# VectorE writes the rounded and the whole weights of two graph-attention layers, and three orders of work change

## What was changed

Stages 3 and 4: VectorE multiplies `e_ps` by `adj` twice, into `wts_hi` (rounded by its type) and into the ring's slot (whole); ScalarE's rounding stays in stage 2 alone. The weighing and adding are done for step p+1 rather than p+2, the exponential for p+2 rather than p+3, and VectorE's `result` goes behind the step's other work. The leaky step moves from VectorE to ScalarE, the last addition of stage 4 from VectorE to GpSimd. ScalarE's copies of transposed blocks go ahead of the evacuation (stages 2 and 3) or of the exponential (stage 1). In stage 1 VectorE's masking of the next step goes ahead of the group's closing work.

```diff
@@ -109,10 +109,10 @@
...
     "max_mm": each(GROUPS), "subbed": each(subtracted(PAIRS, True)), "subbed_dve": each(subtracted(PAIRS, False)), "exp_done": each(PAIRS), "weighed": {3: PAIRS, 4: PAIRS},
-    "summed": each(PAIRS), "acc_out": {2: GROUPS}, "hi_done": each(PAIRS), "lo_done": each(PAIRS),
-    "multiplied": each(PAIRS), "out_evac": each(GROUPS), "out_mm": each(NB), "x_done": {2: NB, 3: NB, 4: 2 * NB},
+    "summed": each(PAIRS), "acc_out": {2: GROUPS}, "hi_done": {2: PAIRS}, "lo_done": each(PAIRS),
+    "multiplied": each(PAIRS), "out_evac": each(GROUPS), "out_mm": each(NB), "x_done": each(NB), "added": {4: NB},
     "base_set": {2: GROUPS}, "var": {2: NB}, "rstd": {2: NB}, "shift": {2: NB},
-    "h_done": {2: NB, 3: NB}, "h_mm": {2: NB, 3: NB}, "h_out": {2: NB, 3: NB}, "chain": {},
+    "h_done": each(NB), "h_mm": {2: NB, 3: NB}, "h_out": {2: NB, 3: NB}, "chain": {},
 }
@@ -626,7 +626,7 @@
...
                 if n == 4:
-                    sp.wait_ge(*s.at("x_done", 2 * done_blocks(g, GB[g] - 1)))
+                    sp.wait_ge(*s.at("added", done_blocks(g, GB[g] - 1)))
                     sp.dma_start(several(out, g), x_g[:, 0:GB[g]]).then_inc(s["stored"], 16)
@@ -917,7 +917,7 @@
...
                 if kind == "out":
-                    pe.wait_ge(*s.at("x_done", (2 if n == 4 else 1) * (done_blocks(a, b) - 1) + 1))
+                    pe.wait_ge(*s.at("x_done", done_blocks(a, b)))
                 if kind == "h":
@@ -1266,6 +1266,8 @@
...
                     leaky_logit(p + 3)
+                if g >= 1 and 0 <= step - 10 < GB[g - 1]:
+                    turned_h_copy_1(g - 1, step - 10)
                 if 0 <= p + 2 < PAIRS:
@@ -1277,8 +1279,6 @@
...
                         normalised_1(g - 1, step - 8)
-                    if 0 <= step - 10 < GB[g - 1]:
-                        turned_h_copy_1(g - 1, step - 10)
             att_copy(GROUPS - 1)
@@ -1366,11 +1366,9 @@
...
             def hi_part(n, t):
-                s = layers[n]
-                if n == 2:
-                    act.wait_ge(*s.at("exp_done", t + 1))
-                else:
-                    act.wait_ge(*s.at("weighed", t + 1))
+
+                s = layers[n]
+                act.wait_ge(*s.at("exp_done", t + 1))
@@ -1398,6 +1396,12 @@
...
                                scale=stat_g[:, k, 9:10]).then_inc(s["h_done"], 1)
+
+            def leaky(n, g, k):
+
+                s = layers[n]
+                act.wait_ge(*s.at("x_done", done_blocks(g, k)))
+                act.activation(x_g[:, k, :], x_g[:, k, :], ACT.Prelu, alpha=0.01).then_inc(s["h_done"], 1)
@@ -1416,21 +1420,23 @@
...
                         sum_copy(g)
-                    if 0 <= p + 1 < PAIRS:
+                    if n == 2 and 0 <= p + 1 < PAIRS:
                         hi_part(n, p + 1)
+                    if n < 4 and g >= 1 and 0 <= step - H_STEP[n] - 1 < GB[g - 1]:
+                        turned_h_copy(n, g - 1, step - H_STEP[n] - 1)
                     if n > 2 and q < PAIRS:
                         evacuate(n, q)
+                    if n > 2 and g >= 1 and 0 <= step - 1 < GB[g - 1]:
+                        leaky(n, g - 1, step - 1)
                     if step == TOPS_AT + 1 and 0 <= g + 1 < GROUPS:
                         max_copy(n, g + 1)
-                    if 0 <= p + 3 < PAIRS:
-                        exponential(n, p + 3)
+                    if 0 <= p + (3 if n == 2 else 2) < PAIRS:
+                        exponential(n, p + (3 if n == 2 else 2))
                     if q % STEPS == STEPS - 1 and q // STEPS + 1 < GROUPS:
...
                             normalised(g - 1, step - 2)
-                        if n < 4 and 0 <= step - H_STEP[n] - 1 < GB[g - 1]:
-                            turned_h_copy(n, g - 1, step - H_STEP[n] - 1)
                 out_copy(n, GROUPS - 1)
@@ -1443,10 +1449,15 @@
...
                             normalised(GROUPS - 1, k)
+                    if n == 4 and g == 2:
+                        for k in range(GB[-1]):
+                            leaky(3, GROUPS - 1, k)
                     if n > 2 and g == 4:
...
                 attend(n)
+            for k in range(GB[-1]):
+                leaky(4, GROUPS - 1, k)
@@ -1729,6 +1740,8 @@
...
                 g, step = divmod(p, STEPS)
+                if p + 1 < PAIRS:
+                    attention(p + 1)
                 if g >= 1:
@@ -1742,8 +1755,6 @@
...
                         result_1(g - 1, step - 7)
-                if p + 1 < PAIRS:
-                    attention(p + 1)
                 if p >= 0:
@@ -1865,9 +1876,12 @@
...
                 dve.wait_ge(*s.at("exp_done", t + 1))
+
+                wait_past(dve, *s.at("multiplied", t - 1))
+                edges = adj_ring[:, t % ADJ_RING, :, 0:GW[t // STEPS]]
+                dve.tensor_tensor(wts_hi[:, t % 2, :, 0:GW[t // STEPS]], e_ps[:, :, 0:GW[t // STEPS]], edges, ALU.mult)
                 dve.tensor_tensor(slot_of(t), e_ps[:, :, 0:GW[t // STEPS]],
-                                  adj_ring[:, t % ADJ_RING, :, 0:GW[t // STEPS]], ALU.mult)\
-                   .then_inc(s["weighed"], 1)
+                                  edges, ALU.mult).then_inc(s["weighed"], 1)
@@ -1908,23 +1922,14 @@
...
                     dve.wait_ge(*s.at("base_in", 16 * (g + 1)))
-                per = 2 if n == 4 else 1
                 dve.scalar_tensor_tensor(out=x_k, in0=bank[:, 0:D], scalar=stat_g[:, k, 11:12], in1=x_k, op0=ALU.mult,
                                          op1=ALU.add).then_inc(s["x_done"], 1)
-                dve.wait_ge(*s.at("x_done", per * (done - 1) + 1))
                 if n == 2:
+                    dve.wait_ge(*s.at("x_done", done))
                     link(s, dve.bn_stats(stat_g[:, k, 0:6], x_k))
...
                        .then_inc(s["var"], 1)
-                    return
-                leaky = dve.scalar_tensor_tensor(out=x_k, in0=x_k, scalar=0.01, in1=x_k, op0=ALU.mult, op1=ALU.max)
-                if n == 3:
-                    leaky.then_inc(s["h_done"], 1)
-                    return
-                link(s, leaky)
-                dve.wait_ge(*s.at("extra_in", 16 * (g + 1)))
-                dve.tensor_tensor(x_k, x_k, h_g[:, k, :], ALU.add).then_inc(s["x_done"], 1)
@@ -1938,14 +1943,15 @@
...
                     q = p + LEAD
-                    if g >= 1:
+                    if n == 2 and g >= 1:
                         if 0 <= step - 1 < GB[g - 1]:
                             result(n, g - 1, step - 1)
-                        if n == 2 and 0 <= step - 2 < GB[g - 1]:
+                        if 0 <= step - 2 < GB[g - 1]:
                             shift(g - 1, step - 2)
-                    if n > 2 and 0 <= p + 2 < PAIRS:
-                        weigh(n, p + 2)
-                    if 0 <= p + 2 < PAIRS:
+                    if n > 2 and 0 <= p + 1 < PAIRS:
+                        weigh(n, p + 1)
+                        add_up(n, p + 1)
+                    if n == 2 and 0 <= p + 2 < PAIRS:
                         add_up(n, p + 2)
@@ -1961,6 +1967,8 @@
...
                         query_lo_part(n, q // STEPS + 1)
+                    if n > 2 and g >= 1 and step < GB[g - 1]:
+                        result(n, g - 1, step)
@@ -2083,7 +2091,7 @@
...
                 wide = GW[t // STEPS]
-                pool.wait_ge(*s.at("hi_done", t + 1))
+                pool.wait_ge(*s.at("hi_done" if n == 2 else "weighed", t + 1))
                 nc.gpsimd.tensor_tensor(wts_lo[:, t % 2, :, 0:wide], slot_of(t),
@@ -2100,6 +2108,13 @@
...
                   .then_inc(s["rstd"], 1)
+
+            def add_old(g, k):
+
+                s = layers[4]
+                pool.wait_ge(*s.at("h_done", done_blocks(g, k)))
+                pool.wait_ge(*s.at("extra_in", 16 * (g + 1)))
+                nc.gpsimd.tensor_tensor(x_g[:, k, :], x_g[:, k, :], h_g[:, k, :], ALU.add).then_inc(s["added"], 1)
@@ -2116,6 +2131,8 @@
...
                         subtract_top(n, p + 4)
+                    if n == 4 and g >= 1 and 0 <= step - 2 < GB[g - 1]:
+                        add_old(g - 1, step - 2)
                     if n == 2:
@@ -2128,6 +2145,8 @@
...
                         rstd_of(GROUPS - 1, k)
+            for k in range(GB[-1]):
+                add_old(GROUPS - 1, k)
```

## What the kernel has to compute

```python
# stage 1
e = jnp.where(adj_a != 0, jnp.exp(-jax.nn.leaky_relu(scores, 0.01)), 0.0)
attn = e / (jnp.sum(e, axis=1, keepdims=True) + 1e-05)
x_a = attn @ h
...
# stages 3 and 4: W_stack[0], W_stack[1]
def _gat_layer(x, W, adj):
    proj = x @ W
    Wh, Ws = jnp.split(proj, 2, axis=-1)
    scores = Wh @ Ws.T
    a = jax.nn.softmax(scores, axis=-1) * adj
    out = a @ Wh
    out = out + x
    return jax.nn.leaky_relu(out, NEG_SLOPE)
...
x = x + _L3_gnn_ref(h, adj, L3_gnn_W_stack)   # the old x is added after stage 4
```

## Where the time went without the edit

| | |
|---|---|
| median of three runs | 2916.88 us (2916.86 to 2919.37) |
| profiled execution | 2918.81 us, span 2917.0 us |
| busy share PE, DVE, ACT, POOL | 92%, 75%, 52%, 65% |
| steps of TensorE in stage 3: starts of successive matmuls | 2000.24, 2000.41, 2000.59, 2000.77 us |
| PE waits of over 1 us, 1800 to 2280 us (stage 3) | 13.4 for `wts_lo` (all of it in 2210 to 2300), 10.1 for `hto_g`, 4.3 for `x_g`, 1.8 for `out_t` |
| PE waits of over 1 us, 2450 to 2830 us (stage 4) | 14.0 for ACT `ring`, 9.2 for `x_g`, 1.1 for `wts_lo` |
| stage 1, 640 to 1150 us: busy shares | PE 45.78, DVE 37.48, ACT 25.52, POOL 30.99 us of 51 (means of ten stretches) |
| 2880 to 2900 us (end of stage 4) | PE 12.66, DVE 18.16, ACT 7.83, POOL 10.67 us of 20 |

### One profiled run, no edit

How to read it: one execution, slowest core, us unless ns; L and a number is a source line. 1 busy time by engine, 2 the same in 40 slices (tenths; PEclk the granted TensorE clock), 3 DMA queues, 4 the chain that set the end, 5 groups by cost and what they waited for, 6 DMA issues and landing times. The chain is left out here.

```text
span 2917.0 us, 43574 instructions
## 1 busy us (share of the span) xinstructions
PE 2671.0 (92%) x15160; PEld 2496.7 (86%) x15160; DVE 2184.1 (75%) x3946; ACT 1527.4 (52%) x2775; POOL 1901.5 (65%) x1244
## 2 busy tenths in 40 slices
PE   3999989999888989999999899999998899999997
PEld 3777778888888878999999789999997699999996
DVE  7888876777777757777777547777778367877787
ACT  4777756555555542444444545555555355555544
POOL 4555526777777722878888508777787057777776
PEclk9999999999999999999999999999999999999999
DMA  4444452233333314334333213333334213333233
GB/s 158 154 158 159 162 182 76 82 99 101 94 93 91 115 47 147 98 109 130 119 108 94 84 53 99 106 105 98 118 109 134 77 60 103 104 108 104 91 98 107
DMA packets 176188, 315.91 MB, mean 108 GB/s; under 512 B 13792, under 2 KB 115552, under 8 KB 172640
## 3 DMA queue, kind: packets, MB, share of 16 engines
q1 hardware_dynamic: 175968, 313.13, 34.2%
HBM read 275.59 MB, written 37.49 MB: 107 GB/s over the span
## 5 line engine op out<-in xcount | busy, mean ns | idle before, releaser
L2087 POOL TENSOR_TENSOR wts_lo<-ring,wts_hi 128x768 fp32r<-128x768 f32 (+1 forms) x351 | 630.5, 1797 | 326.3 <-ACT wts_hi L1376 325.7
L2095 POOL TENSOR_TENSOR ring<-ring,top_m 128x768 f32<-128x768 f32 (+1 forms) x321 | 594.1, 1852 | 241.3 <-ACT top_m L1365 241.3
L1002 PE MATMUL ps<-wts_hi,values 128*128 128x384 f32 (+1 forms) x1404 | 491.3, 350 | 35.6 <-POOL wts_lo L2087 32.5
L967 PE MATMUL ps<-q_hi,keys 128*128 128x384 f32 (+1 forms) x1404 | 479.9, 342 | 38.6 <-ACT ring L1345 14.8
L1004 PE MATMUL ps<-wts_lo,values 128*128 128x384 f32 (+1 forms) x1404 | 470.8, 335 | 0.0
L1006 PE MATMUL ps<-wts_hi,values 128*128 128x384 f32 (+1 forms) x1404 | 470.8, 335 | 0.0
L969 PE MATMUL ps<-q_hi,keys 128*128 128x384 f32 (+1 forms) x1404 | 466.8, 333 | 0.0
L968 PE MATMUL ps<-q_lo,keys 128*128 128x384 f32 (+1 forms) x1404 | 466.8, 332 | 0.0
L1376 ACT ACTIVATE wts_hi<-ring 128x768 fp32r<-128x768 f32 (+1 forms) x351 | 287.2, 818 | 336.1 <-PE ps L1006 327.5
L1841 DVE TENSOR_TENSOR ps<-ps,ring 128x384 f32<-128x384 f32 (+1 forms) x648 | 354.9, 548 | 58.6 <-ACT ring L1345 24.1
L1002 PEld LDWEIGHTS ps<-wts_hi,values 128*128 128x128 f32 x1404 | 267.6, 191 | 52.3 <-POOL wts_lo L2087 42.8
(11 more groups left out here) (197 smaller groups left out, 6078.4 us busy)
## 6 DMA issues: line engine op xcount, KB each, us to landing
adj_ring<-in_adj_t SPq DMA_DIRECT2D x312, 384.0 KB, 3.1
adj<-in_adj_t SPq DMA_DIRECT2D x104, 384.0 KB, 3.1
row_in<-in_adj SPq DMA_DIRECT2D x26, 1024.0 KB, 5.3
row_in<-in_adj SPq DMA_DIRECT2D x26, 640.0 KB, 4.0
adj_ring<-in_adj_t_end SPq DMA_DIRECT2D x39, 256.0 KB, 3.1
ht_g<-ht_mid SPq DMA_DIRECT2D x24, 384.0 KB, 4.1
ht_mid<-hto_g SPq DMA_DIRECT2D x16, 384.0 KB, 4.8
ring<-ht_mid SPq DMA_DIRECT2D x16, 384.0 KB, 5.7
```

What stands on the lines that cost most here:

```text
L967: pe.matmul(bank, keys[:, i, 0, of_j], q_hi[:, i, 0:GW[g]], start=(i == 0), stop=False)
L1002: pe.matmul(bank, values[:, jb, 0, of_d], hi[:, u, 0:wide], start=(jb == 0), stop=False, skip_group_check=True)
L2087: nc.gpsimd.tensor_tensor(wts_lo[:, t % 2, :, 0:wide], slot_of(t), wts_hi[:, t % 2, :, 0:wide].bitcast(F32), ALU.subtract)\
L2095: nc.gpsimd.tensor_tensor(slot_of(t), slot_of(t), top_m[:, None, 0:GW[g]].broadcast_to((P, 2, GW[g])), ALU.subtract).then_inc(s["subbed"], 1)
```

## On the chip

The edit saved 2.9% of the run time.

The changed kernel takes 2833.27 us (median of four runs, 2831.13 to 2834.79) against 2918.12 us, a ratio of 0.971 (95% interval 0.969 to 0.972): 85 us less, where 42 were forecast.

A forecast was written before the change was run, and what follows sets the result against it. TensorE was taken to set the pace where the change acts, except at the ends of stages 3 and 4. From 2917 us, less 30 and 30, plus 20, came 2877; the forecast said 2875 us, range 2838 to 2912.

The forecast's parts named there:

- TensorE stays the bound, with a second weighing on VectorE: Stages 3 and 4: a pair costs VectorE 3.84 us, under TensorE's 4.24 us, so TensorE still sets the pace.
- Stage 1, 30 us back of 41.7 + 13.6 us of waits: Stage 1: reordering VectorE's masking and ScalarE's copies returns 30 us of TensorE's waits for low part and copied block.
- Scores of stages 3 and 4, 30 us of some 40: Stages 3 and 4 away from the ends: of TensorE's waits, some 16 and 24 us, 30 us come back.
- The ends, 20 us: Last 18 pairs of stages 3 and 4: the second weighing lengthens the exponential-weighing-adding loop, costing 10 us a stage.
- Slower, if VectorE fell behind by 0.3 us a pair: Stages 3 and 4: VectorE, held at its first weighing, loses 60 us over 200 pairs; 2974 us whole; slower, chance 0.18.

## Afterwards

### Why the prediction was right in its direction and wrong in its size

**The main cause.** The 85 us come from TensorE's waits in two places, 105.5 us gained, less 17.7 us lost at the ends of stages 3 and 4 and 3.8 us in other stages. In stage 1, 51.3 us: VectorE now masks the next step ahead of the group's closing work, which alone gave 39.6 us, and ScalarE copies a transposed block ahead of the exponential, which alone gave 17.4. The two overlap, as both together gave less than their sum. The scores of stages 3 and 4 (first to last score matmul) gained 16.9 and 37.3 us, 54.2 in all. In stage 4 it is enough that the leaky step and the last addition left VectorE: with them moved, but one weighing and ScalarE's rounding as before, the scores took 490.2 us, against 529.6 before and 492.3 with the whole change. In stage 3 that kernel's scores took 494.6 us, against 512.3 and 495.4, but ScalarE's new order of copies came with it. Of the 23.2 us that the weight loads waited there before, 12.3 were for ScalarE's copy of a transposed block, and that wait is gone in each kernel with the new order, also where the leaky step was put back on VectorE (502.0 us). By these rows the copy order has the larger part of stage 3; that is argued, as no run has it alone.

The second weighing, which the change is named for, brought nothing on top. It heals part of the same waits in another way: with two weighings and the closing work back on VectorE, stage 4's scores took 508.4 us, 21.2 less than before. At the ends (last score to the next stage, or to the end), which got 17.7 us longer, taking it out of the last 18 steps gave back 11.9 us. With one weighing and the old leads the two stages are 22.2 us shorter (1103.7 against 1125.9 us).

**TensorE stays the bound, with a second weighing on VectorE: right.** The sum was 3.84 us of VectorE a pair against 4.24 us of TensorE. Its rows mixed narrow steps with wide ones: a wide pair takes VectorE 3.95 us (0.955, 0.948 and 0.945 us and two maxima of 0.549 us), still less. With the change TensorE's matmuls are busy 489 of 492 us of stage 4's scores, VectorE 415.

**Stage 1, 30 us back of 41.7 + 13.6 us of waits: mis-sized.** It gave 51.3 us. **Scores of stages 3 and 4, 30 us of some 40: mis-sized.** They gave 54.2 us. This is the step that failed: what TensorE gets back, 60 us forecast and 105.5 measured. Both terms took a quarter to a half off the waits with no row as a reason, the waits were read in the matmul's rows, whose modelled ends hide some 0.3 us of each wait, and the clock was put at nothing. The weight loads' waits had the sizes. In stage 1 they fell from 74.8 to 25.1 us: the two old waits, 65.2 us, went whole, and a new one of 17.6 us came, for a PSUM bank that VectorE's closing work still reads. In stage 3's scores they fell from 23.2 to 5.1 us. In stage 4's they fell from 35.4 to 6.4 us, and five stretches of 3.4 us at a granted clock of 0.5 are gone, by estimate 8.5 us; together that is 37.5 us, against 37.3 measured. Nor did the prediction say which part of the change would end the waits of stages 3 and 4.

**The ends, 20 us: right in the sum, in part by luck.** They took 17.7 us. The prediction had 27 us for the second weighing, less what the result's new place would give back. With one weighing, and ScalarE rounding, in the last 18 steps alone, 11.9 us came back, the kernel took 2819.46 us, and ScalarE's wait for the adding at the end of stage 4 went from 35.1 to 0.4 us: the loop was the right mechanism, at less than half its price. The other 5.8 us come with the shorter leads or what else differs there, the granted clock among it, and the runs do not part them. The result's new place gave nothing, as behind step p is ahead of step p+1: two kernels with the result in either place had the same list of VectorE instructions and the same times, 508.4 us for stage 4's scores in both.

**Slower, if VectorE fell behind by 0.3 us a pair: did not happen**, as VectorE had room. Where the closing work was put back beside the second weighing, VectorE was busy 443 of 507 us and stage 4's scores took 508.4 us, 16.1 us more. Even so that is 21.2 us less than in the kernel before.

**Why the closing work was dear.** The leaky step took 1.80 us and the addition 1.95 us in stage 4's scores, and the leaky step 0.42 us where GpSimd was idle as it began. At a group's start in the kernel before, VectorE's leaky step began 0.01 us after a GpSimd subtraction of 1.84 us and ended 0.27 us after it. SBUF — State Buffer in the Trainium skill (SBUF: two separate sides) says that a VectorE operation with two SBUF inputs and a GpSimd operation that reads SBUF take turns for whole instructions. The trace agrees to 0.15 us: 0.42 us behind the GpSimd operation would end at 2511.41 us, and the leaky step ended at 2511.26.

What stays open: how much of the 21.2 us that stage 4 gains with the closing work still on VectorE is ScalarE's lost rounding, how much the changed leads, and how much the rarer meetings with GpSimd (1.55 us a block, not 3.74). In stage 3, ScalarE's new copy order was in every run, so its share of the 16.9 us is read from the waits and not from a run of its own.

### What to carry to other kernels

Where TensorE sets the pace, price a wait by the idle time of its weight loads and by the granted clock beside it, and take all of it unless a row says which part stays. Then ask what the engine will wait for next: here a new wait of 17.6 us took the place of 65.2. When a change bundles two remedies for one wait, ask what each costs: here, in the last stage, moving 3.7 us of VectorE work per block to ScalarE and GpSimd healed it alone, and the second weighing was only paid for, at the ends. Before crediting a new place in an engine's list, write out the list over two steps: the end of one is the start of the next.

### What the runs showed of the hardware that was not expected

The same two VectorE operations, 128x256 with two SBUF inputs, took 1.80 and 1.95 us in one kernel and 1.13 and 0.43 us in another, with GpSimd as busy (369 us of 529 before, 367 of 507 with the closing work put back beside two weighings): by these rows what counts is when they meet. GpSimd did the addition in 0.75 us between its own operations, less than half of what it took on VectorE beside them.
